# A two-block transformer in one program: single score steps, statistics spread over experts, weights folded later, V token by token

## The chip, the cores and the metric

The kernel runs on one core of a Trainium2 chip. The metric is the device time of one execution in microseconds (us). The engines are TensorE (PE; its weight loads are PEld), VectorE (DVE), ScalarE (ACT), GpSimd (POOL) and SyncE (SP), which issues most of the transfers. Each engine works through its own list of instructions in order, and semaphores tie the lists together.

## The reference

One sequence of 2048 tokens with 128 channels, in fp32, goes through six layers, each behind a layer norm and with a residual:

```
x = x + 0.5 * ffn0(norm(x))      # 8 experts, top 2, hidden 512, GELU
x = x + attn0(norm(x))           # 16 heads of 8, rotary part, causal softmax
x = x + 0.5 * ffn0(norm(x))
x = x + 0.5 * ffn1(norm(x))      # 16 experts, top 8, plus a shared one, hidden 128, SiLU
x = x + attn1(norm(x))           # one head of 128, rotary, full softmax
x = x + 0.5 * ffn1(norm(x))
```

Every expert is computed for every token and then weighted with its routing weight, zero for those not chosen.

## The kernel before, in words

The tokens stand in 16 tiles of 128, in 4 groups of 512. The program names its layers F0a, A0, F0b, F1a, A1 and F1b, and each engine has its list written out in this order. Most products keep fp32 precision by three matmuls on a high and a low part: `split3` (L504 on, its three matmuls are L506, L507 and L508). So every value that goes into a matmul is first copied as a high part by ScalarE, and VectorE subtracts that copy to get the low part.

**Feed-forward 0** (F0a, F0b). For each group and each of 8 experts `f0_pe` issues "up" (four blocks of three 512-column matmuls into four PSUM banks), then "down" of the expert before (12 matmuls). ScalarE does GELU (L822) and the high part `h_hi` (L827), VectorE the low part `h_lo` (L833), the scaling with the broadcast routing weights `cwb` (L841) and the sum (L849). VectorE's order within expert e is: `h_lo` of the first half, scaling of expert e-1, `h_lo` of the second half, sum of expert e-1. Into four places of this order (ahead of the scaling, behind it, behind the second `h_lo`, at the end) a tuple such as `F0_FIRST` puts so many steps each of a "prelude", the work for the next group: statistics of the layer norm (L453, L458, then twelve small operations L413 to L429), the normalised tokens `xn` (L476), the low part of the transposed tokens `xT_lo` (L502), the routing (L532 to L568) and a copy of the routing weights (L584). For the very first group the prelude holds the statistics of all three other groups at once. TensorE's parts of the prelude (transposes of the tokens L493, routing logits, transposes of the routing weights L575) come at the ends of experts 2, 3 and 6, ScalarE's (copy L498, exponential L541) at experts 3 and 4.

At the start the weights of the experts are loaded by SP, one expert at a time, and split into high and low parts by ScalarE and GpSimd (L759, L762). SP issues in program order: the weights of experts 0 to 4, the store and the first two broadcasts of routing weights (`cwd`, `cwb`, two experts each), the weights of experts 5 to 7, the loads for attention 0, then, when all weights are split, a store of 2 MB of split weights to DRAM (`w0d`, L1969), and behind it the other broadcasts.

Attention 0's small weights are multiplied out on TensorE during the first group (`a0_pe_weights`, 16 steps, L1075 and L1078, one behind each block of up of experts 4 to 7), and split by ScalarE and VectorE at the end of that group.

**Attention 0** (A0). Four quads of four heads. There are two streams: the row maxima (step MX: one matmul of up to 512 columns, L1327, and one VectorE reduction, L1462 or, with the mask, L1459) and, later, the scores (step S: matmul L1348, exponential on ScalarE L1436) and the values (L1297, 16 matmuls of two key tiles). `a0_steps` gives every step of every kind a position on one axis and sorts; each engine walks the same sorted list, with what it has to do of each step. The maxima of a quad and the scores of the quad before run beside each other. A key tile's scores for four heads were two steps, of two heads each, at the key tile's position and 0.48 times its width later; behind the second one of every other key tile the values follow. Maxima share four PSUM banks with the transposes, the scores have three banks of their own.

**Mixture layers** (F1a, F1b, `f1_pe` and its like). For each group 17 experts: gate, up and down products on TensorE, SiLU on ScalarE (L1001), the product with `cwb` on GpSimd (L937), the product with up on VectorE (L1042), high and low parts (L984, L1015). Preludes again go by tables: `PE_STEPS`, `ACT_STEPS`, `DVE_STEPS` with three places an expert (ahead of `hs_lo`, behind it, behind `hs`). In `inner_dve`, the prelude of group 1 holds the statistics of groups 2 and 3 as `rest`.

**Attention 1** (A1). `a1_*_prep` makes K and V of the four groups: K, its swapped form and V as products of the weights with the transposed tokens, three `split3` of 512 columns; V is copied by ScalarE and transposed back by TensorE (L1649, L1643). VectorE multiplies with the rotary tables (L1664, L1666), adds (`kf`, L1670), subtracts (`k_lo` L1676, `v_lo` L1678), and makes `xT_lo` and `xn` for the groups to come. After group 0's part stands the whole of the last group's statistics (`start_last`).

## Time and profile before

| what | us |
|---|---|
| median of 3 runs (1498.86 to 1501.35) | 1499.08 |
| the profiled execution | 1498.51 |
| its span, first to last instruction | 1496.6 |
| PE busy | 1395.3 (93%) |
| DVE busy | 1087.7 (73%) |
| ACT busy | 943.9 (63%) |
| POOL busy | 418.2 (28%) |

How to read the rows: each row of the order of time has the start, the duration, the engine, the line, the operation, what it writes and reads, its shape and its count; in brackets stands the idle time of the engine just before and what ended it. A matmul's end is modelled, so the distance of two starts says what it costs; a 512-column matmul at full clock is followed by the next after less than its printed duration. Idle time of an engine that nobody waits for costs nothing.

### The profile page before, as it was taken

To read this page: it belongs to the slowest core of one execution; us is meant where nothing else is said; L and a number is where in the kernel's file an instruction comes from. 1 tells how busy PE (TensorE), PEld (TensorE's weight loads), DVE (VectorE), ACT (ScalarE), POOL (GpSimd) and SP (SyncE) were. 2 spreads that over 40 slices of the span, in tenths; PEclk is the share of its full clock that TensorE was granted. 3 is DMA by queue.
4 is the path that set the end of the run, shared out by engine and by line. 5 is a ranking of instruction groups with operands and counts; after the bars stand their busy time and mean duration, and the time that the engine had idled before them with its cause. 6 is when DMAs were issued, how large, how long until landed. Compare 5 with 4: busy or idle time off the path is not lost. (4 is left out here: it accounts for less than half of the span.)

```text
span 1496.6 us, 21346 instructions
## 1 busy us (share of the span) xinstructions
PE 1395.3 (93%) x7180; PEld 1010.8 (68%) x7180; DVE 1087.7 (73%) x2559; ACT 943.9 (63%) x1641; POOL 418.2 (28%) x530
## 2 busy tenths in 40 slices
PE   5899997899999999999989999999997799989997
PEld 4678886555555555555558888777775588877776
DVE  6467687888877777777417677888787677868765
ACT  5468884356766767767768888745553455455554
POOL 6200002532252342421100000865552000025554
PEclk9899999899999999999999999999999899999999
DMA  5501010000000000000014111023321100022222
GB/s 156 145 29 51 35 57 1 1 0 2 1 1 1 1 1 1 1 1 1 1 40 174 57 43 43 30 113 114 114 93 57 42 15 15 8 86 95 105 114 85
DMA packets 24236, 72.25 MB, mean 48 GB/s; under 512 B 2624, under 2 KB 13120, under 8 KB 19584
## 3 DMA queue, kind: packets, MB, share of 16 engines
q1 hardware_dynamic: 23408, 70.86, 13.4%
q8 instruction: 57, 0.93, 0.2%
q14 instruction: 51, 0.42, 0.1%
q10 hardware_dynamic: 720, 0.04, 0.0%
HBM read 67.35 MB, written 3.54 MB: 47 GB/s over the span
## 5 line engine op out<-in xcount | busy, mean ns | idle before, releaser
L1462 DVE TENSOR_REDUCE mx<-ps 128x1 f32<-128x384 f32 (+2 forms) x384 | 218.1, 601 | 62.8 <-PE ps L1327 62.0
L1327 PE MATMUL ps<-kT_m,qT_m 128*128 128x512 f32 (+3 forms) x640 | 215.9, 407 | 10.3 <-POOL qT_m L1534 3.4
L822 ACT ACTIVATE h<-ps,b1T 128x512 f32<-128x512 f32 x256 | 167.1, 682 | 79.6 <-PE ps L508 67.7
L1436 ACT ACTIVATE prob<-ps 128x512 f32<-128x512 f32 (+1 forms) x320 | 161.7, 584 | 77.0 <-PE ps L1348 75.4
L833 DVE TENSOR_TENSOR h_lo<-h,h_hi 128x1024 fp32r<-128x1024 f32 x128 | 161.8, 1265 | 58.2 <-ACT h_hi L827 58.2
L1327 PEld LDWEIGHTS ps<-kT_m,qT_m 128*128 128x128 f32 x640 | 116.4, 192 | 98.2 <-DVE mx L1462 36.5
L1459 DVE CUSTOM_DVE_ANT_0 ps<-ps,maskw 128x512 f32<-128x512 f32 (+3 forms) x256 | 155.5, 623 | 29.8 <-PE ps L1327 29.3
L1436 ACT ACTIVATE probx<-ps 128x512 f32<-128x512 f32 (+2 forms) x320 | 135.5, 500 | 62.1 <-PE ps L1348 61.1
L984 ACT ACTIVATE hs_hi<-hs 128x512 fp32r<-128x512 f32 x136 | 85.9, 631 | 121.0 <-DVE hs L1042 120.9
L1015 DVE TENSOR_TENSOR hs_lo<-hs,hs_hi 128x512 fp32r<-128x512 f32 x136 | 110.6, 813 | 69.0 <-ACT hs_hi L984 66.9
L937 POOL TENSOR_TENSOR sgw<-sg,cwb1a 128x512 f32<-128x512 f32 x64 | 84.8, 1325 | 266.5 <-ACT sg L1001 258.4
L827 ACT ACTIVATE h_hi<-h 128x1024 fp32r<-128x1024 f32 x128 | 135.8, 1061 | 4.1
L1348 PE MATMUL ps<-qT_b,xT_hi 128*128 128x512 f32 (+3 forms) x384 | 120.5, 390 | 1.9 <-ACT probx L1436 1.3
L506 PE MATMUL ps<-xT_hi,M 128*128 128x512 f32 x272 | 111.2, 409 | 8.0 <-ACT sg L1001 7.7
L506 PE MATMUL ps<-xT_hi,W 128*128 128x512 f32 x256 | 109.3, 427 | 0.8 <-DVE x L1487 0.8
L506 PE MATMUL ps<-h_hi,W 128*128 128x512 f32 x256 | 102.6, 401 | 7.5 <-DVE h_lo L833 7.5
L508 PE MATMUL ps<-xT_hi,M 128*128 128x512 f32 x272 | 108.2, 398 | 0.0
L507 PE MATMUL ps<-xT_lo,M 128*128 128x512 f32 x272 | 107.6, 396 | 0.0
L937 POOL TENSOR_TENSOR sgw<-sg,cwb1b 128x512 f32<-128x512 f32 x64 | 88.9, 1393 | 65.6 <-ACT sg L1001 63.6
L507 PE MATMUL ps<-xT_lo,W 128*128 128x512 f32 x256 | 103.7, 405 | 0.0
L508 PE MATMUL ps<-xT_hi,W 128*128 128x512 f32 x256 | 103.7, 405 | 0.0
L508 PE MATMUL ps<-h_hi,W 128*128 128x512 f32 x256 | 101.0, 395 | 0.0
(234 smaller groups left out, 3021.4 us busy)
## 6 DMA issues: line engine op xcount, KB each, us to landing
cwb<-cwd SPq DMA_DIRECT2D x32, 512.0 KB, 3.6
cwb1a<-cwd SPq DMA_DIRECT2D x16, 1024.0 KB, 4.6
cwb1b<-cwd SPq DMA_DIRECT2D x16, 1024.0 KB, 4.6
wraw<-in_W SPq DMA_DIRECT2D x16, 256.0 KB, 3.4
m1raw<-in_m SPq DMA_DIRECT2D x1, 3264.0 KB, 13.2
w0d<-W SPq DMA_DIRECT2D x1, 2048.0 KB, 9.2
W<-w0d SPq DMA_DIRECT2D x1, 2048.0 KB, 9.5
tabq<-in_rope SPq DMA_DIRECT2D x8, 256.0 KB, 3.0
```

Of the source, the lines that this page charges most:

```text
L506: nc.tensor.matmul(o, w_hi, m_hi, start=start, stop=False)
L507: nc.tensor.matmul(o, w_hi, m_lo, start=False, stop=False)
L508: return nc.tensor.matmul(o, w_lo, m_hi, start=False, stop=stop)
L822: nc.scalar.activation(h[:, c, :], ps[:, c, :], ACT.Gelu, bias=b1T[:, e * CH + c:e * CH + c + 1]).then_inc(h_done, 1)
L827: nc.scalar.activation(h_hi[:, slot:slot + 2, :], h[:, c - 1:c + 1, :], ACT.Copy).then_inc(h_hi_done, 1)
L833: nc.vector.tensor_tensor(h_lo[:, slot:slot + 2, :], h[:, 2 * pair:2 * pair + 2, :], h_hi[:, slot:slot + 2, :], ALU.subtract).then_inc(h_l ...
L937: nc.gpsimd.tensor_tensor(sgw[:, j % 2, :], sg[:, (j + 1) % 3, :], cwb1[q % 2][:, j % CW1, :], ALU.mult).then_inc(sgw_done, 1)
L1327: nc.tensor.matmul(o, qT_m[:, g % 2, hd, t * P:(t + 1) * P], kT_m[:, k0:k1], start=True, stop=True).then_inc(mx_ps, 1)
L1348: nc.tensor.matmul(ps[:, a0_s_bank(quad, i), jd * P:], keys, queries[:, jd * P:], start=True, stop=True).then_inc(s0_ps, 1)
L1436: nc.scalar.activation(slots(quad, u, hd, hd + 1)[:, 0, jd * P:], ps[:, a0_s_bank(quad, i), jd * P:], ACT.Exp, scale=SCALE0).then_inc(exp0 ...
L1459: nc.vector.tensor_tensor_reduce(out=ps[:, bank, 0:w], in0=ps[:, bank, 0:w], in1=maskw[:, GW - w:], scale=1.0, scalar=NEG, op0=ALU.add, op ...
L1462: nc.vector.tensor_reduce(out=mx0[:, g % 2, t, hd, c:c + 1], in_=ps[:, bank, 0:w], axis=AX.X, op=ALU.max).then_inc(mx_done, 1)
```

## The change

1. F0a, group 0: VectorE's steps of the prelude are placed later and thinner (`F0_FIRST`); TensorE's come at the ends of experts 4, 5 and 7 (`PE_AT`), ScalarE's ahead of expert 5's first and expert 6's third GELU (`ACT_AT`). SP issues the second broadcast behind the weights of expert 5 instead of ahead of them. Attention 0's weights are multiplied and split in group 1 instead of group 0.
2. A0: a step S is one head instead of two; the four stand 0.24 of the width apart, and the causal step follows at 0.73 instead of 0.49.
3. Mixture layers, group 0: ten instead of four steps of `rest` come ahead of the routing, the others one at a time.
4. A1: V is made token by token, with the tokens as weights, straight into its final layout, and alternates between two banks; the copy and the transposes go. The sum `kf` and the low part `k_lo` move from VectorE to GpSimd, `kf` in two buffers. The tokens' transposes of the next group stand behind V on TensorE, their copy behind V's on ScalarE.

```diff
-            for _ in range(4 if rest else 0):
+            for _ in range((10 if kind else 4) if rest else 0):
...
-        DVE_STEPS = ({0: (0, 0, 1), 2: (0, 0, 1), 3: (0, 1, 1), 4: (0, 1, 1), 7: (0, 1, 1), 8: (1, 1, 1), 9: (1, 1, 1), 10: (1, 1, 0), 11: (1, 1, 0),
-                      12: (1, 1, 1), 13: (1, 1, 1), 14: (1, 1, 1)},
+        DVE_STEPS = ({0: (0, 0, 1), 2: (0, 0, 1), 3: (0, 1, 1), 4: (0, 1, 1), 5: (1, 1, 1), 6: (1, 1, 1), 7: (0, 1, 1), 8: (1, 1, 1), 9: (1, 1, 1),
+                      10: (1, 0, 0), 11: (0, 1, 0), 12: (0, 1, 0), 13: (0, 1, 0), 14: (0, 1, 1), 15: (0, 1, 0)},
...
-                if e in (2, 3, 6):
+                if e in PE_AT[u > 0]:
                     go_on(prelude)
...
-                if e == 3:
-                    go_on(prelude)
                 for c in range(CH):
-                    if e == 4 and c == 2:
+                    if (e, c) in ACT_AT[u > 0]:
                         go_on(prelude)
...
-        F0_FIRST = ((3, 3, 3, 3), (3, 3, 1, 0), (0, 0, 0, 1), (0, 0, 0, 2), (0, 0, 0, 1), (2, 2, 1, 1), (0, 0, 0, 1), (0, 0, 0, 0))
+        F0_FIRST = ((0, 0, 1, 1), (1, 1, 1, 1), (2, 2, 2, 2), (2, 2, 1, 0), (0, 0, 0, 0), (0, 0, 1, 0), (2, 0, 1, 2), (2, 2, 0, 1))
+        PE_AT = ((4, 5, 7), (2, 3, 6))
+        ACT_AT = (((5, 0), (6, 2)), ((3, 0), (4, 2)))
...
         def a0_pe_weights(pe):
             pe.wait_ge(a0w_loaded, 64)
+            if begun("A0"):
+                pe.wait_ge(x_done, 1)
...
-                        add(at, "S", g, kt, 0)
-                        add(at + 0.48 * min(4, 4 * g + 4 - kt), "S", g, kt, 1)
+                        for hd in range(4):
+                            add(at + 0.24 * hd * min(4, 4 * g + 4 - kt), "S", g, kt, hd)
                         if kt >= 4 * g:
-                            add(at + 0.49 * min(4, 4 * g + 4 - kt), "CAUSAL", g, kt)
+                            add(at + 0.73 * min(4, 4 * g + 4 - kt), "CAUSAL", g, kt)
...
         def a1_pe_prep(pe, n, g, last):
             pe.wait_ge(xT_done, n + g + 1)
             m = (xT_hi[:, ds(g * GW, GW)], xT_lo[:, ds(g * GW, GW)])
-            for bank, w in ((2, WV), (0, WK), (1, WKS)):
+            wait(pe, kr_done, 2 * g)
+            for bank, w in ((0, WK), (1, WKS)):
                 split3(pe, ps[:, bank, :], a1w_hi[:, w, :], a1w_lo[:, w, :], *m).then_inc(kv_ps, 1)
+            wait(pe, v1_done, g - 1)
+            for t in range(GT):
+                w = slice(g * GW + t * P, g * GW + (t + 1) * P)
+                done = split3(pe, ps[:, 2 + g % 2, t * P:(t + 1) * P], xT_hi[:, w], xT_lo[:, w], a1w_hi[:, WV, :], a1w_lo[:, WV, :])
+            done.then_inc(v_ps, 1)
             if not last:
                 pre_pe_xT(pe, n + g + 1)
-            pe.wait_ge(vT1_done, g + 1)
-            wait(pe, v1_done, g)
-            for t in range(GT):
-                done = nc.tensor.transpose(ps[:, 3, t * P:(t + 1) * P], vT1[:, t * P:(t + 1) * P], identf[:])
-            done.then_inc(v_ps, 1)
...
+        def a1_pool_prep(pool, g):
+
+            pool.wait_ge(kr_done, 2 * g + 2)
+            wait(pool, k1_hi_done, g - 1)
+            nc.gpsimd.tensor_tensor(kf[:, g % 2, :], kr1[:], kr2[:], ALU.add).then_inc(kf_done, 1)
+            pool.wait_ge(k1_hi_done, g + 1)
+            nc.gpsimd.tensor_tensor(k1_lo[:, ds(g * GW, GW)], kf[:, g % 2, :], k1_hi[:, ds(g * GW, GW)], ALU.subtract).then_inc(k1_done, 1)
...
                         f0_sp_spread(sp, 0, 0)
+                    if e == 6:
                         f0_sp_spread(sp, 0, 1)
...
-                    main(pe, 0, u, n, r, True, name in ("F0a", "F1a"), prelude_pe(pe, n + 1, r + 1, 1, k), *((a0_pe_weights(pe), ahead) if name in a0_along else ()))
+                    main(pe, 0, u, n, r, True, name in ("F0a", "F1a"), prelude_pe(pe, n + 1, r + 1, 1, k), *((None, ahead) if name == "F0a" else ()))
                     for g in range(1, GROUPS - 1):
-                        main(pe, g, u + g, n + g, r + g, False, False, prelude_pe(pe, n + g + 1, r + g + 1, g + 1, k))
+                        main(pe, g, u + g, n + g, r + g, False, False, prelude_pe(pe, n + g + 1, r + g + 1, g + 1, k),
+                             *((a0_pe_weights(pe),) if name in a0_along and g == 1 else ()))
```

## Rows read from the trace of the kernel before

**Rows 1.** Stretches of F0a and A0: length, busy (x) of PE, PEld, DVE, ACT, POOL, clock, DMA
```profile
0.00:239.90 239.90, 217.11 (x965) 172.65 (x965) 160.58 (x343) 167.46 (x219) 32.96 (x53) 0.96 0.23 74
239.90:779.00 539.10, 513.72 (x2964) 298.19 (x2962) 391.02 (x1067) 346.30 (x771) 171.04 (x311) 0.98 0.00 1
```

**Rows 2.** Order of time, TensorE, F0a; then stretches with the granted clock
```profile
14.08 0.38 PE L506 MATMUL ps<-gate_hi,xT_hi 128*128 128x8 f32 x1 [3.56 <-DVE xT_lo L502]
...
16.66 0.77 PE L506 MATMUL ps<-xT_hi,W 128*128 128x512 f32 x1
...
28.41 0.49 PE L506 MATMUL ps<-h_hi,W 128*128 128x512 f32 x1 [2.47 <-DVE h_lo L833]
...
38.90 0.65 PE L493 MATMUL ps<-identf,xn 128*128 128x128 f32 x4 [1.72 <-DVE xn L476]
...
50.77 1.03 PE L1075 MATMUL ps<-a0up,a0raw 64*128 64x12 f32 x4 [2.88 <-DMA rope<-in_rope]
...
74.57 0.40 PE L506 MATMUL ps<-xT_hi,W 128*128 128x512 f32 x1
...
81.10 0.50 PE L506 MATMUL ps<-h_hi,W 128*128 128x512 f32 x1
...
93.81 0.40 PE L506 MATMUL ps<-xT_hi,W 128*128 128x512 f32 x1
...
96.63 0.40 PE L506 MATMUL ps<-h_hi,W 128*128 128x512 f32 x1
...
30.04:33.02 2.98, 2.98 (x8) 2.34 (x7) 2.84 (x8) 1.64 (x3) 1.44 (x3) 0.50 0.68 215
50.77:63.70 12.93, 12.93 (x39) 10.04 (x40) 1.23 (x1) 6.97 (x8) 0.00 (x0) 0.50 0.31 125
```

**Rows 3.** GpSimd and SP in order of time, F0a; transfers: KB, us to landing
```profile
31.58 0.62 POOL L759 TENSOR_SCALAR W<-wraw 128x512 fp32r<-128x512 f32 x1 [4.74 <-DMA wraw<-in_W]
...
46.45 0.43 SPq L733 DMA_DIRECT2D cwb<-cwd  x1
...
cwb<-cwd SPq DMA_DIRECT2D x1, 512.0 KB, 10.0
```

**Rows 4.** Order of time, group 1 of F0a; ScalarE's table load in group 0
```profile
110.95 0.60 PE L493 MATMUL ps<-identf,xn 128*128 128x128 f32 x4
111.15 0.75 DVE L841 SCALAR_TENSOR_TENSOR ytmp<-ps,b2T,cwb 128x512 f32<-128x512 f32 x1 [1.11 <-PE ps L508]
111.82 1.22 DVE L833 TENSOR_TENSOR h_lo<-h,h_hi 128x1024 fp32r<-128x1024 f32 x1
...
55.62 1.28 ACT L541 ACT_TABLE_LOAD   x1
```

**Rows 5.** Waits, 300 to 700 us (us in total, times, longest); order of time, A0
```profile
DVE mx L1462 <- PE ps L1327: 59.9, 43, 2.3
...
PEld ps L1327 <- DVE mx L1462: 32.3, 78, 0.8
...
DVE ps L1459 <- PE ps L1327: 24.8, 22, 2.3
...
PEld ps L1327 <- DVE mx L1459: 16.5, 43, 0.8
...
L1327 PE MATMUL ps<-kT_m,qT_m 128*128 128x512 f32 (+3 forms) x553 | 182.8, 398 | 3.6 <-DVE mx L1462 1.3 <-DVE mx L1459 0.5 <-ACT qn_a L1416 0.3
...
474.70 0.64 PE L1297 MATMUL ps<-probx,vq 128*32 128x512 f32 x4
...
477.09 1.29 DVE L1462 TENSOR_REDUCE mx<-ps 128x1 f32<-128x512 f32 x2 [1.54 <-PE ps L1327]
```

**Rows 6.** Order of time, F1a, group 0
```profile
1010.73 1.29 POOL L937 TENSOR_TENSOR sgw<-sg,cwb1b 128x512 f32<-128x512 f32 x1 [1.34 <-ACT sg L1001]
1010.80 1.24 DVE L429 SCALAR_TENSOR_TENSOR nt<-nt 128x8 f32<-128x8 f32 x1
...
1017.97 0.47 PE L506 MATMUL ps<-xT_hi,M 128*128 128x512 f32 x1 [2.34 <-ACT sg L1001]
```

**Rows 7.** Order of time, A1, preparation
```profile
1151.21 0.68 DVE L1670 TENSOR_TENSOR kf<-kr 128x512 f32<-128x512 f32 x1
...
1159.67 0.79 PE L506 MATMUL ps<-xT_hi,a1w_hi 128*128 128x512 f32 x1 [4.77 <-DVE xT_lo L502]
...
1171.41 0.47 PE L506 MATMUL ps<-k_hi,q_hi 128*128 128x512 f32 x1 [2.75 <-DVE q_lo L1706]
```

More of the change, by code:

```diff
@@ L182, in program @@
             kr2 = sb("kr2", [P, GW], F32, s)
-            kf = sb("kf", [P, GW], F32, s)
-            vT1 = sb("vT1", [P, GW], F32, s)
+            kf = sb("kf", [P, 2, GW], F32, s)
         with ExitStack() as s:
@@ L324, in program @@
         v_ps = sem("v_ps")
-        vT1_done = sem("vT1_done")
         kr_done = sem("kr_done")
@@ L1235, in a0_steps @@
                     turn += 1
-                elif step[1:6] == (QUADS - 1, "S", GROUPS - 1, 0, 1):
+                elif step[1:6] == (QUADS - 1, "S", GROUPS - 1, 0, 2):
                     placed.append((step, None, (held[0], held[1])))
@@ L1334, in a0_pe_step @@
             elif kind == "S":
-                g, kt, half = args
+                g, kt, hd = args
                 jd, u = a0_jd(g, kt), a0_unit(g, kt)
-                if kt == 0 and half == 0:
+                if kt == 0 and hd == 0:
                     if quad == 0 and g == 0:
@@ L1340, in a0_pe_step @@
                     pe.wait_ge(bm_done, 8 * quad + 2 * g + 2)
-                if kt == 4 * g and half == 0:
+                if kt == 4 * g and hd == 0:
                     pe.wait_ge(kts_done, 4 * quad + g + 1)
-                for hd in (2 * half, 2 * half + 1):
-                    i = 4 * u + hd
-                    keys, queries = kT_s[:, kt * P:(kt + 1) * P], qT_b[g % 2][hd]
-                    apart = 4 if quad == QUADS - 1 and i >= LAST_S + 3 else 2
-                    pe.wait_ge(exp0_done, SS * quad + (i - apart if i > 2 else 0) + CREDIT)
-                    nc.tensor.matmul(ps[:, a0_s_bank(quad, i), jd * P:], keys, queries[:, jd * P:], start=True, stop=True).then_inc(s0_ps, 1)
-                if half and kt % 2 and kt > 1:
+                i = 4 * u + hd
+                keys, queries = kT_s[:, kt * P:(kt + 1) * P], qT_b[g % 2][hd]
+                apart = 4 if quad == QUADS - 1 and i >= LAST_S + 3 else 2
+                pe.wait_ge(exp0_done, SS * quad + (i - apart if i > 2 else 0) + CREDIT)
+                nc.tensor.matmul(ps[:, a0_s_bank(quad, i), jd * P:], keys, queries[:, jd * P:], start=True, stop=True).then_inc(s0_ps, 1)
+                if hd == 3 and kt % 2 and kt > 1:
                     a0_pe_values(pe, quad, g, kt - 3)
                     a0_pe_values(pe, quad, g, kt - 2)
-                elif half and kt == 1 and g:
+                elif hd == 3 and kt == 1 and g:
                     a0_pe_values(pe, quad, g - 1, 4 * g - 2)
@@ L1427, in a0_act_step @@
             elif kind == "S":
-                g, kt, half = args
+                g, kt, hd = args
                 jd, u = a0_jd(g, kt), a0_unit(g, kt)
                 wait(act, pv_ps, 40 * quad + u - 3 + RING)
-                if "F0a" in layers and quad == 0 and u == 2 and half == 0:
+                if "F0a" in layers and quad == 0 and u == 2 and hd == 0:
                     act.wait_ge(w0_saved, 16)
-                for hd in (2 * half, 2 * half + 1):
-                    i = 4 * u + hd
-                    act.wait_ge(s0_ps, SS * quad + i + 1)
-                    nc.scalar.activation(slots(quad, u, hd, hd + 1)[:, 0, jd * P:], ps[:, a0_s_bank(quad, i), jd * P:], ACT.Exp, scale=SCALE0).then_inc(exp0_done, 1)
-                if kt == 1 and g and half:
+                i = 4 * u + hd
+                act.wait_ge(s0_ps, SS * quad + i + 1)
+                nc.scalar.activation(slots(quad, u, hd, hd + 1)[:, 0, jd * P:], ps[:, a0_s_bank(quad, i), jd * P:], ACT.Exp, scale=SCALE0).then_inc(exp0_done, 1)
+                if kt == 1 and g and hd == 3:
                     a0_act_values(act, quad, g - 1)
@@ L1662, in a1_dve_prep @@
             dve.wait_ge(tabk_loaded, 16 * g + 16)
-            dve.wait_ge(kv_ps, 3 * g + 2)
+            wait(dve, kf_done, g)
+            dve.wait_ge(kv_ps, 2 * g + 1)
             nc.vector.tensor_tensor(kr1[:], ps[:, 0, :], tabk[:, 0, :], ALU.mult).then_inc(kr_done, 1)
-            dve.wait_ge(kv_ps, 3 * g + 3)
+            dve.wait_ge(kv_ps, 2 * g + 2)
             nc.vector.tensor_tensor(kr2[:], ps[:, 1, :], tabk[:, 1, :], ALU.mult).then_inc(kr_done, 1)
@@ L1668, in a1_dve_prep @@
                 pre_dve_xT(dve, n + g + 1, g + 1)
-            dve.wait_ge(kr_done, 2 * g + 2)
-            nc.vector.tensor_tensor(kf[:], kr1[:], kr2[:], ALU.add).then_inc(kf_done, 1)
             if g + 2 < GROUPS:
@@ L2028, in _ @@
                     a1_split_pool(pool)
+                if name == "A1":
+                    for g in range(GROUPS):
+                        a1_pool_prep(pool, g)
                 if kind == "F1":
@@ L2056, in _ @@
                         whole(ahead)
-                    main(act, 0, u, True, prelude_act(act, n + 1, r + 1, 1, k, bool(k)), *((a0_act_weights(act),) if name in a0_along else ()))
+                    main(act, 0, u, True, prelude_act(act, n + 1, r + 1, 1, k, bool(k)))
                     for g in range(1, GROUPS - 1):
-                        main(act, g, u + g, False, prelude_act(act, n + g + 1, r + g + 1, g + 1, k, bool(k)))
+                        main(act, g, u + g, False, prelude_act(act, n + g + 1, r + g + 1, g + 1, k, bool(k)),
+                             *((a0_act_weights(act),) if name in a0_along and g == 1 else ()))
                     main(act, 3, u + 3, False, next_act(act, name, n + 4, r + 4))
@@ L2092, in _ @@
                         else:
-                            main(dve, g, u + g, g == 0, preludes[g], *((a0_dve_weights(dve),) if g == 0 and name in a0_along else ()))
+                            main(dve, g, u + g, g == 0, preludes[g], *((a0_dve_weights(dve),) if g == 1 and name in a0_along else ()))
                     finish(dve, u + 3, 3, following)
```

15 lines of the change are left out of this document (5 added, 10 removed).

## The prediction

> **What bounds the kernel now.** I read the view of stretches first, one stretch per stage [rows 1]: TensorE is busy nearly everywhere, so the time is the sum of what TensorE issues, of the waits in front of it, and of the stretches at its lower clock. Then I took TensorE's order of time in the first feed-forward group [rows 2], the DMA and queue views behind one late transfer [rows 3], the same group one round later as a pattern of the steady state [rows 4], the view of waits and the order of time in attention 0 [rows 5], and the places where the mixture layers and attention 1 stand still [rows 6, 7]. A busy TensorE in attention 0 isn't a full one: VectorE there waits 59.9 + 24.8 = 84.7 us in 400 us for TensorE, 65 times, 1.3 us each [rows 5], and one such wait, 1.54 us, stands right behind a block of values that began at 474.70. The profiled execution took 1498.51 us, 0.57 below the median of the three runs; the sum is made against it.
>
> **Feed-forward 0, group 0: statistics spread, weights moved.** Removed: the wait of 2.47 for h_lo, 1.72 for the normalised tokens, 2.88 for the last of attention 0's loads, together 7.07; and two stretches at half clock, 2.98 and 12.93 us [rows 2]. At clock 0.50 of the record (the level of 1.2 GHz) half of such a stretch is loss, 8.0. Sum 15.0. The sixteen weight steps only move: four of them cost the difference of 74.57 to 81.10 (6.53) and 93.81 to 96.63 (2.82), 3.7 at full clock [rows 2], in group 1 as in group 0. Their two ScalarE copies and two VectorE subtractions go along with them, to the end of group 1, where they stand as they stood before; the wait for the first residual is met long before expert 4. Their loads keep their place on SP. That part costs nothing; without group 1's slack in VectorE it would cost the two subtractions.
>
> What comes instead, three waits. (a) The logits. In the new order VectorE's xT_lo stands behind h_lo of expert 5, that behind the scaling of expert 4, and TensorE asks for xT_lo at the end of the same expert 5. One round of the steady state shows the order of events: down ends and the transposes begin at 110.95, the scaling starts at 111.15, h_lo at 111.82 and takes 1.22 [rows 4]; so even an undisturbed xT_lo comes some 2.7 late. The scaling also needs the second pair of broadcast routing weights, which stands on SP behind the store of W0: issued at 46.45, 10.0 to land, so 56.45 [rows 3]. The broadcast that moves behind expert 5's weights takes one of two large transfers out of the way of a load that GpSimd waited 4.74 for [rows 3]; I give the whole queue (seventh and eighth experts, attention 0's loads, the store) 2 us for that, between 0 and 4.74, nearer the low end since the loads themselves stay. That is 54.4. Behind VectorE's wait for it stand the second half of h_lo of expert 5, which TensorE needs only after expert 6's up, and xT_lo. With scaling 0.75, h_lo 1.22 [rows 4] and a 512-column subtraction of 0.68 like [rows 7]'s, logits start at 57.0. TensorE is there at about 50: eleven halves of an expert at 2.82 from 16.66 [rows 2] are 31, and some 2 for the opening. Wait 7.0, and about 2.7 at the lower clock behind it, by the stretch of 2.98 behind a wait of 2.47 and the logits at 14.08 to 16.66, which took 2.6 [rows 2]. (b) The exponential now comes ahead of ScalarE's third GELU of expert 6, while its input stands on VectorE behind h_lo of the same expert. ScalarE holds 1.22 for that and two table loads of 1.28 [rows 4]; about 1.5 reaches TensorE. (c) The transposes of the routing weights come at the end of expert 7, their input behind the scaling of expert 6, which itself waits for that expert's end: 0.75 [rows 4] and, as an estimate, as much again for the small operations behind it and the signals, 1.7 in all, and 0.5 for the clock. Sum 13.4. **Gain 1.6**, between -3 and +10 (none of (a) beyond 2.7).
>
> **Attention 0: scores one by one.** Nothing is added or removed; 320 pairs of scores become 640 single steps. Listing the positions that the function gives, in the stretch where both streams run: 65 blocks of values; 47 of them stand as maximum, score, score, values, maximum, and 46 will stand as maximum, score, values, maximum. Neighbouring maxima fall from 315 to 127. VectorE sees the block of values as a gap that one score shortens: 2.82 / 12 = 0.235 [rows 2]. VectorE has no slack but this gap: it waits only for TensorE's maxima [rows 5], and TensorE's weight loads wait for VectorE's banks 32.3 + 16.5 us in 121 places. So 47 x 0.235 = **11.0 gained**. Bounds: 65 x 0.235 = 15.3, and 0 if TensorE's slots decide; I take 11.0, since the VectorE rows name TensorE alone. GpSimd's causal step moves with the last score; ScalarE's steps are the same in number. The transpose of outputs stands one score nearer its copy, with several positions to spare.
>
> **Mixture layers, group 0 (twice).** The second batch of statistics no longer runs three operations an expert at the end. One such operation of four values took 1.24, as long as the GpSimd product it fell on (1010.73, 1.29), and TensorE stood 2.34 at 1017.97 [rows 6]. The new places lie in front of the product's consumer, where GpSimd has ended. One, ahead of expert 6's product, still falls on GpSimd behind ScalarE's table loads: I charge 0.7, between 0 and 1.24. **Gain 2 x (2.34 - 0.7) = 3.3**, between 2 and 4.7.
>
> **Attention 1's preparation.** Off VectorE go kf and k_lo, 2 x 0.68 a group [rows 7]; on GpSimd each becomes one of 1.29 [rows 6]. Four transposes and a copy of V go; V's twelve 128-column matmuls replace three of 512. The long wait is 4.77 at 1159.67 for xT_lo [rows 7], and the statistics of the last group stand in VectorE's queue ahead of it, before and after. VectorE's two saved operations ahead of it, 1.4, are given back, since the next tokens' transposes now stand behind V and ScalarE's copy of V: about 1.2. At the end scores may start about 0.9 before 1171.41, but their fourth part waits for k_lo through two GpSimd operations, 1.2 longer than on VectorE. GpSimd has nothing else queued until the second mixture layer. I take **0**, between -3 and +2. SP's table loads follow the same products as before.
>
> A 2-input operation on GpSimd beside VectorE is where a rule speaks against the change: the Trainium skill, "SBUF — State Buffer", "Who interferes with whom", says that the port pair which VectorE shares with GpSimd is an exclusive lock for the whole instruction. By that rule kf and k_lo could hold VectorE's normalisation for a whole GpSimd operation each; the trace agrees with it in the 1.24 above, and the sum would be 3 us higher.
>
> **Sum.** 1.6 + 11.0 + 3.3 + 0 = 15.9; 1498.5 - 15.9 = **1482.6**.
>
> **The rivals.** *Attention 0 gains nothing*: the change does not do there what it seems to, because TensorE's slots, not VectorE's gap, set the pace; 513.72 of 539.10 us busy [rows 1] speaks for it, the 84.7 of VectorE against. 1498.5 - 4.9 = 1493.6. *The opening gives all*: the broadcast lands before it is needed, and (a) shrinks to its order: about 10 more, 1472.6; the 10.0 to land speaks against. *The port*: in attention 1 VectorE's normalisations and the small statistics run beside kf and k_lo and lose one GpSimd operation of 1.29 in two groups, 3 in all with the clock: 1485.6. The 1.24 speaks for it; that most GpSimd operations there fall beside PSUM reads speaks against. *Slower*: in attention 0 a score that stood behind another now stands behind a maximum that may wait for VectorE, and starves ScalarE. Maxima directly in front of a score rise from 255 to 459; 121 waits among the 553 maxima in the 400 us, 48.8 / 121 = 0.40 each [rows 5], give 204 x 0.22 x 0.40 = 18 lost where 11 was gained: 1511.6. It decides from 4.9 / 204 = 0.024 us an added place. Against it: the bank that a maximum waits for is freed sooner when maxima come singly.
>
> **How the numbers follow.** Forecast 0.42, attention 0 nothing 0.17, opening all 0.14, port 0.14, slower 0.13. The slower case is left out of the range, as are the ends of the others: 1472 to 1497; the forecast's own range, one term at a time at its bounds, is 1474 to 1494. A difference of 0.2%, 3 us, is about what a measurement of this kernel tells from none. The first, third and fourth case are faster by more, and most of the second: 0.77. Same 0.09, slower 0.14.
>
> **What would show it.** Right: group 1 begins near 77, with a wait for xT_lo of about 7 in front of logits at 57 and one of under 2 in front of cwpad's transposes; no L1075 at half clock; attention 0 some 11 shorter, VectorE's wait behind a block of values near 1.3 rather than 1.54; no wait of 2.34 in the mixture layers; attention 1's wait near 4.77 still there. Wrong: attention 0 as long as 539 or longer, a broadcast that lands before 50, or scores of attention 1 that begin later than the sum of the earlier gains allows.

## The result, and the profile after

The changed kernel takes 1491.86 us (median of 20 runs, 1485.83 to 1499.49) against 1500.22 (20 runs, 1497.83 to 1505.18): ratio 0.9946, 95% interval 0.9934 to 0.9958, which is 8.1 us at 1500. The forecast was 15.9. So it is faster by 0.5%, half of what was forecast. The profiled execution took 1491.53, and its span is 1489.8 against 1496.6, 6.8 shorter.

The view of stretches of the changed kernel, the two stages that answer to [rows 1]:

```profile
0.00:239.60 239.60, 216.45 (x963) 171.84 (x964) 162.22 (x343) 167.48 (x219) 32.92 (x53) 0.98 0.24 74
239.60:770.90 531.30, 507.14 (x2964) 303.24 (x2963) 394.61 (x1068) 348.71 (x771) 171.34 (x311) 0.98 0.00 1
```

The opening is as long as before (239.60 against 239.90); attention 0 is 7.8 shorter (531.30 against 539.10). That is the whole gain: 8.1 by the end of attention 0, of the 6.8 that the whole span is shorter, so what comes after it loses 1.3.

**The opening.** TensorE's three waits in order of time, and the granted clock (the column after the busy times) behind two of them:

```profile
41.93 0.50 PE L504 MATMUL ps<-h_hi,W 128*128 128x512 f32 x1 [2.33 <-DVE h_lo L829]
...
59.79 0.27 PE L504 MATMUL ps<-gate_hi,xT_hi 128*128 128x8 f32 x1 [2.58 <-DVE xT_lo L500]
...
78.02 0.66 PE L573 MATMUL ps<-identf,cwpad 128*128 128x128 f32 x4 [2.34 <-DVE cwpad L566]
...
42.00:47.00 5.00, 5.00 (x15) 3.98 (x16) 4.93 (x6) 2.30 (x3) 3.93 (x4) 0.66 0.88 175
60.00:67.00 7.00, 7.00 (x24) 5.99 (x24) 0.35 (x2) 2.47 (x4) 0.00 (x0) 0.51 0.00 0
```

Of the three waits of [rows 2] that were to go, 1.72 and 2.88 are gone and 2.47 has become 0.58 (at 27.85). Others have come: 2.58 for the logits (7.0 forecast), 2.34 for the routing weights (1.7 forecast), and 2.33 for h_lo at 42, which was not foreseen. VectorE and GpSimd ahead of that one, then VectorE's scaling ahead of the logits, and the broadcast of routing weights that this scaling needs, issued at 46.33 (KB, us to landing):

```profile
35.83 1.25 DVE L411 TENSOR_SCALAR nt<-mv 128x12 f32<-128x12 f32 x1
...
37.12 0.56 DVE L414 TENSOR_SCALAR nt<-nt 128x12 int32<-128x12 int32 x1
...
38.20 2.52 POOL L760 TENSOR_TENSOR W<-wraw,W 128x512 fp32r<-128x512 f32 x2
38.24 1.28 DVE L417 TENSOR_SCALAR nt<-nt 128x12 int32<-128x12 int32 x1
39.56 1.18 DVE L421 TENSOR_TENSOR nt<-nt 128x12 f32<-128x12 f32 x1
40.67 1.21 DVE L829 TENSOR_TENSOR h_lo<-h,h_hi 128x1024 fp32r<-128x1024 f32 x1
...
57.25 0.75 DVE L837 SCALAR_TENSOR_TENSOR ytmp<-ps,b2T,cwb 128x512 f32<-128x512 f32 x1 [1.12 <-PE ps L506]
...
cwb<-cwd SPq DMA_DIRECT2D x1, 512.0 KB, 10.7
```

Four operations of twelve values each take 0.56 to 1.28, and h_lo stands behind them. The scaling waits for TensorE, but the broadcast was hardly earlier: it landed at 57.0 (46.33 + 10.7), not at 54.4 as forecast, and the product to be scaled was there at 57.2. It does not show as a wait only because TensorE, which the forecast has in front of the logits at about 50, comes there at 57.2 (59.79 - 2.58).

**Attention 0.** Waits from 300 to 700 us, as in [rows 5]; then places in order of time; then the stretch behind the first of them:

```profile
DVE mx L1460 <- PE ps L1327: 44.9, 39, 2.0
DVE ps L1457 <- PE ps L1327: 28.9, 27, 2.9
...
PEld ps L1327 <- DVE mx L1460: 38.3, 87, 0.8
...
PEld ps L1327 <- DVE mx L1457: 20.4, 53, 0.8
...
290.12 0.66 PE L1327 MATMUL ps<-kT_m,qT_m 128*128 128x384 f32 x1 [2.73 <-DVE mx L1457]
...
316.31 0.60 ACT L1434 ACTIVATE probx<-ps 128x512 f32<-128x512 f32 x1 [0.44 <-PE ps L1347]
...
473.86 0.69 DVE L1460 TENSOR_REDUCE mx<-ps 128x1 f32<-128x512 f32 x1 [1.31 <-PE ps L1327]
...
710.50 1.16 ACT L1434 ACTIVATE probx<-ps 128x512 f32<-128x512 f32 x2
...
288.00:296.00 8.00, 5.88 (x21) 5.42 (x21) 6.07 (x18) 2.90 (x7) 3.91 (x7) 0.57 0.01 3
```

The same two exponentials in the kernel before:

```profile
315.09 0.60 ACT L1436 ACTIVATE probx<-ps 128x512 f32<-128x512 f32 x1 [0.49 <-PE ps L1348]
...
719.71 1.16 ACT L1436 ACTIVATE probx<-ps 128x512 f32<-128x512 f32 x2
```

At the place in [rows 5], VectorE's wait behind a block of values is 1.31 where it was 1.54: one score less, as forecast. Its waits for TensorE sum to 73.8 in these 400 us (84.7 before), and TensorE's weight loads wait 58.7 for its banks (48.8). Between the two exponentials the kernel gains 10.4: from 1.22 behind (316.31 - 315.09) to 9.21 ahead (719.71 - 710.50). Ahead of them it loses 1.5, as the opening had ended 0.3 ahead: TensorE stands 2.73 at 290, and its clock from 288 to 296 is 0.57. By the end of attention 0 the lead is 8.1, so 1.1 goes behind the last of these rows.

**Mixture layer, end of group 0.** VectorE, GpSimd and TensorE in order of time, and the stretch behind:

```profile
1004.08 1.52 POOL L935 TENSOR_TENSOR sgw<-sg,cwb1b 128x512 f32<-128x512 f32 x1 [0.18 <-ACT sg L999]
...
1004.36 1.26 DVE L427 SCALAR_TENSOR_TENSOR nt<-nt 128x8 f32<-128x8 f32 x1
...
1005.54 0.68 DVE L1040 TENSOR_TENSOR hs<-sgw,ps 128x512 f32<-128x512 f32 x1
...
1009.58 0.77 PE L504 MATMUL ps<-xT_hi,M 128*128 128x512 f32 x1 [2.34 <-ACT sg L999]
...
1010.00:1015.00 5.00, 5.00 (x15) 3.96 (x15) 4.17 (x9) 2.21 (x4) 0.90 (x1) 0.50 0.57 210
```

The wait of 2.34 of [rows 6] is still there, now with half clock behind it (full clock before), and the same wait stands in the second layer. One statistics operation, in front of expert 13's product (1005.54), ends with GpSimd's instruction (1005.62 and 1005.60).

**Attention 1's preparation.** TensorE's waits, which answer to [rows 7]:

```profile
1153.59 0.79 PE L504 MATMUL ps<-xT_hi,a1w_hi 128*128 128x512 f32 x1 [3.18 <-DVE xT_lo L500]
...
1167.74 0.50 PE L504 MATMUL ps<-k_hi,q_hi 128*128 128x512 f32 x1 [0.74 <-POOL k_lo L1681]
```

The long wait falls from 4.77 to 3.18, an earlier one of 0.98 grows to 1.44, and the scores wait 0.74 for GpSimd's low part where they waited 2.75 for VectorE. The stretch is as long as before all the same: from the transposes that end the mixture layer to the second batch of scores 33.30 (1138.75 to 1172.05) against 33.31 (1144.62 to 1177.93), at a mean granted clock of 0.75 against 0.86.

### The profile page after: what moved, and what is told of

It is laid out like the page before. It is cut to its first block and busy times, and to the rows that moved or that the text cites. A ratio compares the mean times of both kernels' runs of the same rounds, so it can differ in the third digit from the quotient of the medians.

```text
span 1489.8 us, 21698 instructions
## 1 busy us (share of the span) xinstructions
PE 1392.0 (93%) x7200; PEld 1018.4 (68%) x7200; DVE 1087.9 (73%) x2551; ACT 944.0 (63%) x1637; POOL 428.4 (29%) x538
## 5 line engine op out<-in xcount | busy, mean ns | idle before, releaser
L1327 PE MATMUL ps<-kT_m,qT_m 128*128 128x512 f32 (+3 forms) x640 | 240.5, 407 | 11.4 <-DVE mx L1457 4.0
L1327 PEld LDWEIGHTS ps<-kT_m,qT_m 128*128 128x128 f32 x640 | 120.7, 193 | 97.2 <-DVE mx L1460 40.7
L1434 ACT ACTIVATE probx<-ps 128x512 f32<-128x512 f32 (+2 forms) x320 | 138.5, 502 | 53.9 <-PE ps L1347 51.5
L1347 PE MATMUL ps<-qT_b,xT_hi 128*128 128x512 f32 (+3 forms) x384 | 139.2, 388 | 1.2 <-ACT probx L1434 0.5
L504 PE MATMUL ps<-h_hi,W 128*128 128x512 f32 x256 | 102.5, 400 | 8.3 <-DVE h_lo L829 8.3
L505 PE MATMUL ps<-h_lo,W 128*128 128x512 f32 x256 | 100.8, 394 | 0.0
```

The costliest lines, as they stand in the source:

```text
L504: nc.tensor.matmul(o, w_hi, m_hi, start=start, stop=False)
L505: nc.tensor.matmul(o, w_hi, m_lo, start=False, stop=False)
L1327: nc.tensor.matmul(o, qT_m[:, g % 2, hd, t * P:(t + 1) * P], kT_m[:, k0:k1], start=True, stop=True).then_inc(mx_ps, 1)
L1347: nc.tensor.matmul(ps[:, a0_s_bank(quad, i), jd * P:], keys, queries[:, jd * P:], start=True, stop=True).then_inc(s0_ps, 1)
L1434: nc.scalar.activation(slots(quad, u, hd, hd + 1)[:, 0, jd * P:], ps[:, a0_s_bank(quad, i), jd * P:], ACT.Exp, scale=SCALE0).then_inc(exp0 ...
```

## The experiments

Ratios are to the kernel before, run beside each; 0.001 is 1.5 us.

### Each part alone

Attention 0: the diff's lines in the placing of the steps and in the three S branches. Weights: the wait for x_done, and TensorE's, ScalarE's and VectorE's folding handed to group 1. Statistics (called the spread below): F0_FIRST, the places of transposes, logits and routing, and the second broadcast. Mixture layers: the diff's first two places, the number of `rest` steps and `DVE_STEPS`. Attention 1: the diff's lines in the preparation.

> The kernel before with attention 0's scores placed one by one and nothing else. Theory: what attention 0 gives is a gain that grows evenly along its 640 exponentials (10.6 us between the tenth and the last in the changed kernel), and the 1.5 us lost at its beginning, where TensorE waits 2.73 for a maximum at 290 and runs at the lower clock behind it, belongs to the same order of steps: the exponentials' lead over before ends between 9 and 10.5, and the time is 1490 to 1491.5. Rival: the lost 1.5 us comes from what stands ahead of attention 0 (the changed opening), so the beginning is as before, the lead ends near 10.7, and the time is 1489.5 or less. Second rival: the gain is shared with another part, and the lead ends under 7.

Measured: 1493.24, ratio 0.9946 (0.9928 to 0.9965). The loss at the start is there too: the exponential of 315.09 stands at 318.04, 2.95 later, where the opening of this kernel had ended 1.5 later. So it belongs to this part.

> The kernel before with attention 0's weight steps folded in group 1, and nothing else changed. Theory: the wait of 2.88 for attention 0's last load and the half clock from 50 to 64 (6.8 us lost) both go, nothing comes for them, and the sixteen steps cost in group 1 what they cost in group 0: 8 to 10 us faster, 1490 to 1492. Rival: the half clock comes back behind another wait (h_lo at 28.41 or the normalised tokens at 38.90), and the steps cost more in group 1: faster by 3 or less.

Measured: 1493.19, ratio 0.9948 (0.9928 to 0.9968). The last residual of the opening (the last addition to `x`) in this kernel, and the stretch that ran at half clock in [rows 2]:

```profile
230.19 0.68 DVE L853 SCALAR_TENSOR_TENSOR x<-ps,x 128x512 f32<-128x512 f32 x1
...
48.00:66.00 18.00, 18.00 (x80) 14.24 (x79) 14.65 (x34) 17.00 (x23) 0.00 (x0) 1.00 0.52 184
```

The same residual in the changed kernel, then in the kernel before:

```profile
239.94 0.68 DVE L849 SCALAR_TENSOR_TENSOR x<-ps,x 128x512 f32<-128x512 f32 x1
...
240.20 0.68 DVE L853 SCALAR_TENSOR_TENSOR x<-ps,x 128x512 f32<-128x512 f32 x1
```

With the weights alone the opening ends at 230.2, 10.0 earlier than before; with the statistics as well at 239.9. The spread takes back 9.7, all of it in group 0, whose residual stands at 88.5 and 98.25. There TensorE's waits behind 20 us sum to 4.4 with the weights alone (2.40 for h_lo, 1.96 for the tokens) and to 8.0 in the changed kernel, and the clocks of 0.66 from 42 to 47 and 0.51 from 60 to 67 cost some 5 more (1.7 and 3.4). Of the three long waits only that of 2.33 stands behind operations that GpSimd held up.

> The kernel before with the opening's statistics spread over experts (with the later places of transposes, logits and routing and the later broadcast), and attention 0's weights still folded in group 0. Theory: small statistics of 0.17 us become 0.5 to 1.3 each, since they now fall on GpSimd's splitting of weights instead of on its wait for a load, and the waits that come for those removed (2.3 at 42, 2.6 at 60, 2.3 at 78) are as large: the opening ends no earlier than before and, with the weights' load wait unchanged, the time is 1499 to 1505. Rival: the spread itself gains and the weights' move loses, which gives 1492 to 1497.

Measured: 1517.57, ratio 1.0106 (1.0089 to 1.0123): worse than expected. The weight steps keep their place at expert 4 while transposes and logits leave the place ahead of them, so TensorE comes earlier and stands 7.27 for attention 0's last load. That part of the loss is the combination's, not the spread's own; neither the theory nor its rival had it.

> The kernel before with the mixture layers' statistics in the new places and nothing else. Theory: one statistics operation in front of expert 13's product still falls on a GpSimd product and takes 1.26 instead of 0.16, and that alone brings back the wait of 2.34 at the boundary to group 1, so nothing is gained: 1499 to 1503, the upper end where TensorE's clock falls behind the wait. Rival: the new places do gain 2 to 4, and it was the shifted attention 0 that lost them: 1496 to 1498.

Measured: 1503.81, ratio 1.0010 (0.9994 to 1.0025), no difference clear of noise; the wait is 2.33.

> The kernel before with attention 1's new preparation and nothing else. Theory: VectorE's saved operations shorten the long wait from 4.77 to 3.2, the wait for the first scores on GpSimd's low part is 0.7 instead of 2.75 on VectorE's, but V's twelve short matmuls and the lower clock around the waits take it back: preparation as long as before within 1, the time 1499 to 1502. Rival: the port; VectorE's normalisations run beside GpSimd's products and the time is 1503 or more. Third: it gains, 1498 or less.

Measured: 1499.80, ratio 0.9994 (0.9981 to 1.0006); long wait 3.15, last wait 0.72; from the transposes to the second batch of scores 33.33. No sign of the port's 1.3 a group.

### The wait in the mixture layers

One operation moved by one place (f1_slot13), and all sixteen moved ahead of expert 6, nine of them where VectorE waits for ScalarE (f1_free):

```diff
-13: (0, 1, 0), 14: (0, 1, 1), 15: (0, 1, 0)}
+13: (0, 0, 1), 14: (0, 1, 1), 15: (0, 1, 0)}
```

```diff
-for _ in range((10 if kind else 4) if rest else 0):
+for _ in range((16 if kind else 4) if rest else 0):
...
-6: (1, 1, 1), ... 11: (0, 1, 0), 12: (0, 1, 0), 13: (0, 1, 0), 14: (0, 1, 1), 15: (0, 1, 0)}
+6: (9, 0, 0), ...}
```

> The changed kernel with one statistics operation a mixture layer moved by one place: from in front of expert 13's product to behind it. Theory: that operation, 1.26 us under GpSimd's product, is what makes TensorE stand 2.34 at the boundary to group 1; the wait falls to 0.4 to 0.9 in both layers and the time falls by 3 to 5.5 (1.5 to 2 a layer, and the half clock behind the wait in the first, 1.7 to 2.7): 1486.5 to 1489. Rival: the wait belongs to the boundary itself (the load of the last four experts' weights, ScalarE's copy of the routing weights), stays at 2.3, and the time stays at 1491 to 1493.

Measured: 1486.37, ratio 0.9915 (0.9889 to 0.9941), against 0.9946 (0.9934 to 0.9958) of the changed kernel: the intervals overlap a little, so its time alone does not settle it. In order of time, f1_slot13:

```profile
1003.01 0.67 DVE L1040 TENSOR_TENSOR hs<-sgw,ps 128x512 f32<-128x512 f32 x1
1003.61 0.65 DVE L427 SCALAR_TENSOR_TENSOR nt<-nt 128x8 f32<-128x8 f32 x1
...
1007.04 0.48 PE L504 MATMUL ps<-xT_hi,M 128*128 128x512 f32 x1 [1.48 <-ACT sg L999]
```

> The changed kernel with all sixteen operations of the second batch of statistics ahead of expert 6's place, the last nine in a row where VectorE waits 2.31 us for ScalarE anyway. Theory: as above for the wait of 2.34, and the 1.25 of one operation in front of expert 6's product goes too, so the waits of 0.71 and 0.27 in the first group fall to 0.7 together: 3.5 to 6.5 faster than the changed kernel, 1485.5 to 1488.5. Rival: nine operations in a row, some 0.2 each, end after ScalarE's table load and make expert 5's low part late: a wait of 0.5 to 1.5 comes earlier in the group, and the gain is under 2.

Measured: 1487.12, ratio 0.9894 (0.9873 to 0.9915), clear of the changed kernel's. In order of time, f1_free:

```profile
989.83 0.17 DVE L417 TENSOR_SCALAR nt<-nt 128x8 int32<-128x8 int32 x1
...
991.64 0.17 DVE L427 SCALAR_TENSOR_TENSOR nt<-nt 128x8 f32<-128x8 f32 x1
...
1012.74 0.48 PE L504 MATMUL ps<-xT_hi,M 128*128 128x512 f32 x1 [1.06 <-ACT sg L999]
```

The operation that moved still takes 0.65 beside GpSimd's product, but it now stands behind VectorE's product, and TensorE's wait falls by 0.86; with all of them where GpSimd is idle, each takes 0.17 and the wait falls by 1.28, about the 1.26 that the one operation took. The 0.4 to 0.9 that the theory gave is not reached: 1.48 stays in the one run and 1.06 in the other (1.10 in its second layer). ScalarE's copy of the routing weights stands ahead of its gate function there, as the rival said; no run moves it, so the cause of this remainder is open.

### The opening's statistics

no_stats is the changed kernel with the spread undone; no_stats_f1_free has f1_free's placing too. stats_late moves the twelve small operations of the spread behind GpSimd's splits:

```diff
-F0_FIRST = ((0, 0, 1, 1), (1, 1, 1, 1), (2, 2, 2, 2), (2, 2, 1, 0), (0, 0, 0, 0), ...
+F0_FIRST = ((0, 0, 1, 1), (1, 1, 1, 1), (0, 0, 0, 0), (0, 0, 6, 6), (1, 0, 0, 0), ...
```

> The changed kernel without the spread of the opening's statistics: the opening's statistics, transposes, logits, routing and broadcast stand as before, attention 0's weights stay in group 1. Theory: the weights' move gives 8 to 10 and the spread takes them back, so this kernel is 7 to 10 us faster than the changed one: 1482 to 1485. Rival: the two overlap in the changed kernel (the spread costs only where the weights stand in group 0, as the wait of 7.27 there suggests), and the time is 1489 to 1492.

Measured: 1486.63, ratio 0.9887 (0.9863 to 0.9912). The spread costs 0.0059, or 8.9 us; the time is nearer the theory's range than the rival's.

> The changed kernel with both repairs: the opening's statistics as before, and the mixture layers' second statistics all ahead of expert 6. Theory: the two are independent, so their gains add: the changed kernel's ratio of 0.9946 less 0.0059 (no spread) less 0.0052 (mixture layers) gives 0.9835, 1475 to 1478. Rival: both gains were partly the same stretches at the lower clock, and what one takes away the clock takes back elsewhere: 1482 to 1486.

Measured: 1480.20, ratio 0.9853 (0.9835 to 0.9872): between the theory and its rival, 0.0018 short of the sum.

> The changed kernel with the opening's twelve small statistics operations moved from experts 2 and 3 to the end of expert 3, when GpSimd has split its last weights or nearly so. Theory: they took up to 1.28 each because of GpSimd's products beside them; behind them they take some 0.2, at most three of them more, and the wait of 2.33 for h_lo at 42 falls under 0.6; the waits of 2.6 at 60 and 2.3 at 78 stay. The opening ends 2 to 5 us earlier than in the changed kernel (237 against 239.9 for the last residual), the time 1487 to 1490. Rival: the wait at 42 is one for ScalarE's high part or for TensorE's own order, and stays within 0.5 of 2.3.

Measured: 1497.64, ratio 0.9965 (0.9945 to 0.9986): not the 2 to 5 us below the changed kernel that were expected; the two intervals overlap. VectorE, GpSimd and TensorE in order of time, stats_late:

```profile
40.85 4.51 POOL L760 TENSOR_TENSOR W<-wraw,W 128x512 fp32r<-128x512 f32 x2
...
44.12 1.27 DVE L411 TENSOR_SCALAR nt<-mv 128x12 f32<-128x12 f32 x1
45.42 0.55 DVE L414 TENSOR_SCALAR nt<-nt 128x12 int32<-128x12 int32 x1
46.01 0.55 DVE L417 TENSOR_SCALAR nt<-nt 128x12 int32<-128x12 int32 x1
46.59 1.23 DVE L421 TENSOR_TENSOR nt<-nt 128x12 f32<-128x12 f32 x1
47.85 1.19 DVE L424 SCALAR_TENSOR_TENSOR nt<-nt 128x12 f32<-128x12 f32 x1
49.07 0.17 DVE L427 SCALAR_TENSOR_TENSOR nt<-nt 128x12 f32<-128x12 f32 x1
...
45.32 1.21 POOL L757 TENSOR_SCALAR W<-wraw 128x512 fp32r<-128x512 f32 x2
46.49 2.52 POOL L760 TENSOR_TENSOR W<-wraw,W 128x512 fp32r<-128x512 f32 x2
...
53.18 1.11 PE L491 MATMUL ps<-identf,xn 128*128 128x128 f32 x4 [5.44 <-DVE xn L474]
```

This shows what sets the length of these operations. GpSimd's instructions end at 45.36, 45.93, 46.53, 47.75 and 49.01 (a row of x2 halved); VectorE's five small operations end at 45.39, 45.97, 46.56, 47.82 and 49.04; the sixth, with GpSimd idle, takes 0.17. The wait for h_lo at 42 is gone, as the theory says. But GpSimd ended at 49, not near 45, and the normalised tokens came too late: 5.44. The cause of the wait at 42 was right; that removing it would gain time was not.

### Attention 0's beginning, and a later opening

```diff
-add(at + 0.24 * hd * ..., "S", g, kt, hd)
+add(at + 0.24 * (hd // 2 * 2 if quad == 0 and g == 0 else hd) * ..., "S", g, kt, hd)
```

> The kernel with both repairs, with the scores of the first quad's first group in pairs again and all others one by one. Theory: the 1.5 us lost at attention 0's beginning are the wait of 2.7 for a maximum and the half clock behind it, which the one-by-one order of the first sixteen scores brings; with pairs there the wait is 1.2, the half clock at 288 to 296 goes, and the exponentials' lead over the same kernel without it is 1 to 2: 1 to 2 faster. Rival: the half clock follows from something else (the masks, the projections), and the beginning stays as it is: same within 0.5.

Measured: 1479.10, ratio 0.9843 (0.9820 to 0.9866), the same as 0.9853 within the intervals. The wait falls from 2.71 to 1.18, as expected, but nothing of it reaches the exponentials: the first maxima stand 1.21 earlier than in the kernel without pairs (259.87 against 261.08), the exponential that stands at 316.31 in the changed kernel only 0.98 earlier (312.24 against 313.22). So the rival holds, and what costs the 1.5 at the beginning stays open.

```diff
-if e in (2, 3, 6):
+if e in ((2, 3, 6) if u else (3, 4, 7)):
...
-F0_FIRST = ((3, 3, 3, 3), (3, 3, 1, 0), (0, 0, 0, 1), (0, 0, 0, 2), (0, 0, 0, 1), (2, 2, 1, 1), (0, 0, 0, 1), (0, 0, 0, 0))
+F0_FIRST = ((3, 0, 6, 3), (3, 3, 1, 0), (0, 0, 0, 0), (0, 0, 0, 1), (0, 0, 0, 2), (0, 0, 0, 1), (2, 2, 1, 1), (0, 0, 0, 1))
```

> The kernel with both repairs, with the first group's transposes, logits and routing one expert later than before, and half of the first h_lo ahead of the aggregates. Theory: the wait of 1.9 for the normalised tokens goes, since GpSimd's products stretch their normalisation to 3.7 and one expert more covers it; the wait of 2.4 for h_lo falls to 1 to 2; nothing comes for them but up to 1 in front of the routing weights' transposes: 1.5 to 3 faster than without. Rival: the routing then comes too late for the first group's end, TensorE waits 2 or more in front of the transposes at the end of expert 7 or for the broadcast in group 1: same or slower.

Measured: 1475.59, ratio 0.9828 (0.9811 to 0.9844); the interval overlaps with that of the kernel without it, 0.9853. The wait for the tokens is gone, and waits for h_lo of 1.88 and 1.52 have come: so its worth is not shown.

### What lowers the clock in the weight steps

The forecast put the half clock of the weight steps down to the wait ahead of them. But of nine profiles with the steps in group 1 from expert 4 on, six show it there as well, with no wait ahead; the changed kernel's profile is one of the other three. First the steps begin at expert 5, two a chunk in expert 7 (weights_from_5); then they are single and spread out (weights_even), both also with the pairs above:

```diff
-if e >= 4:
-    go_on(weights)
+if e >= 5:
+    go_on(weights, 2 if e == 7 else 1)
```

```diff
-    go_on(weights, 2 if e == 7 else 1)
+    go_on(weights)
...
     f0_pe_down(pe, u, e - 1)
+    if e >= 4:
+        go_on(weights)
```

> The kernel of the later opening, with attention 0's sixteen weight steps of group 1 begun one expert later (experts 5 and 6 one a chunk, expert 7 two a chunk), so that an expert of long matmuls lies between the logits and the first step. Theory: the lower clock that 6 of 9 profiles show for 14 us from the first weight steps of group 1 on comes where the logits' twelve short matmuls and the steps' short ones follow each other; apart, it doesn't come: the granted clock is 1.00 from the logits to the end of group 1, group 1 takes 62 to 63 between the two first residuals instead of 68.6, and the time is 3 to 6 below the later opening's, 1470 to 1473. Rival: the steps' short matmuls do it alone; the half clock begins with expert 5's first steps instead, or with expert 7's double ones, and the time is within 2 of 1475.6.

> As weights_from_5, with the first quad's first group of scores in pairs as well. Theory: a second look at the clock of group 1 (1.00 if the theory holds; a drop in either look speaks for the rival), and attention 0's beginning 0.3 to 1 earlier: 1469 to 1473. Rival: the drop is there, 1474 to 1477.

Measured: 1479.04, ratio 0.9855 (0.9832 to 0.9878), and 1479.27, ratio 0.9856 (0.9834 to 0.9879): both above what theory and rival gave.

> The kernel of the later opening with the sixteen weight steps of group 1 one at a time and never next to the logits: one behind each down product of experts 4 to 7's places, one a chunk in experts 5 to 7. Theory: it is short matmuls close together that bring the lower clock (the logits and the first step, or two steps a chunk, as the half clock from 124 to 138 of the run before shows), not the steps as such: full clock through group 1, 62 to 63 between the first two residuals, and some 4 below the run before, 1472 to 1476. Rival: any sixteen such steps bring it in most executions; 67 to 69 between the residuals, 1476 to 1481.

> The same with the first quad's first group of scores in pairs: a second look. Theory: full clock through group 1, 1471 to 1475. Rival: the drop, 1476 to 1480.

Measured: 1476.31, ratio 0.9840 (0.9821 to 0.9860), and 1472.82, ratio 0.9815 (0.9797 to 0.9833): the first on the border of theory and rival, the second as the theory says. Stretches of group 1, first no_stats_f1_free, where the steps follow the logits:

```profile
97.00:111.00 14.00, 14.00 (x41) 10.54 (x41) 1.42 (x2) 7.10 (x9) 0.00 (x0) 0.51 0.00 0
```

then weights_from_5 (single steps, then double ones):

```profile
101.00:120.00 19.00, 19.00 (x99) 14.42 (x99) 9.03 (x25) 12.36 (x16) 0.00 (x0) 1.00 0.09 29
124.00:138.00 14.00, 14.00 (x49) 11.58 (x49) 1.23 (x1) 4.50 (x7) 0.00 (x0) 0.51 0.12 39
```

and weights_even_pairs (all single):

```profile
96.00:126.00 30.00, 30.00 (x158) 22.93 (x157) 13.64 (x33) 18.26 (x24) 0.00 (x0) 1.00 0.06 19
```

TensorE is busy without a gap in all four. In no_stats_f1_free half clock begins with the first steps after the logits, with three long matmuls between the two; in both weights_from_5 kernels it begins behind two steps in one chunk (a block of up); in both weights_even kernels, with single steps apart from the logits, the clock is full. What the drop costs is shown: with the steps from expert 4 on, group 1 takes 62.5 between its residuals in the three profiles at full clock and 68.6 in the six with the drop, and 62.4 in weights_even_pairs, so about 6. What brings it is not: the same order of steps ran at full clock in three profiles of nine, so two more at full clock can be chance. Nor do the times decide it, as weights_even's 0.9840 is no better than the 0.9828 (0.9811 to 0.9844) of opening_later, which differs only in the place of the steps. Both weights_from_5 runs fell in expert 7, as the rival allowed; the theory of the logits alone was too narrow. weights_even_pairs is the fastest kernel of the study, 26.5 us below the one before (1499.35 beside it), though its interval overlaps with opening_later's.

## Why the prediction was right or wrong

**The failed step is the mixture layers' term**, a gain of 3.3 forecast, a loss of 1.5 measured alone (from a loss of 3.8 to a gain of 0.9), 4.8 of the 7.8 us that are missing. The sentence that failed is "The new places lie in front of the product's consumer, where GpSimd has ended." GpSimd begins its next product when ScalarE's gate function is there; at expert 13 that is before VectorE comes to the place (1004.08 against 1004.36). The charge of 0.7 was made for expert 6, where the operation takes 1.25 and TensorE waits 0.27; none was made for expert 13. And the wait was read off the wrong operation. The one of 1.24 at 1010.80 in [rows 6] is gone from that place, and the wait is as long as it was; the kernel before has another, in front of expert 13's product, the very place that the change keeps:

```profile
1012.20 1.79 POOL L937 TENSOR_TENSOR sgw<-sg,cwb1b 128x512 f32<-128x512 f32 x1 [0.19 <-ACT sg L1001]
...
1012.76 1.26 DVE L426 SCALAR_TENSOR_TENSOR nt<-nt 128x8 f32<-128x8 f32 x1
1013.94 0.67 DVE L1042 TENSOR_TENSOR hs<-sgw,ps 128x512 f32<-128x512 f32 x1
```

This one ends at 1014.02, GpSimd's product at 1013.99. Its counterpart in the changed kernel, moved by one place, takes 0.86 out of the wait, and with all such operations moved 1.28 goes.

**Attention 0** was right in mechanism and nearly in size: 11.0 forecast, 10.4 measured between the two exponentials, by VectorE's gap behind the values, 1.54 to 1.31. That gap is shown at one place, and the sum of such waits fell by 10.9. Alone the part gave 8.1 (5.3 to 10.8). The rest is lost at the beginning, in front of the first of the two rows, and at the end; the forecast had counted only the stretch in which both streams run. Neither the rival in which it gains nothing nor the slower one came true: maxima alone do wait more for a bank (58.7 against 48.8), but VectorE waits less.

**The opening** came out near its sum, 0.3 against 1.6, but not by its terms, so that is luck. It is two changes that cancel: the weights' move alone gives 10.0 in the trace (7.8 timed), the spread takes 9.7 (8.9). Term (a) was 2.58, not 7.0, and not because the broadcast was early: it landed at 57.0, later than the 54.4 of the forecast. What failed is "TensorE is there at about 50": it came at 57.2, held up by the wait of 2.33 and by lower clock, and "even an undisturbed xT_lo comes some 2.7 late" was then all that was left to see. Term (b) doesn't show. Term (c) was 2.34 for 1.7. The wait of 2.33 the forecast did not have: spread over experts, the statistics fall on GpSimd's splits. The row for that was at hand for the mixture layers (1.24 in [rows 6]), and not carried over. It is a part of the 9.7, not the whole: stats_late has no such wait and is no faster. "That part costs nothing", of the weights' move, holds only where the clock stays: group 1 takes 62.5 in the run of the weights alone, but 68.6 in no_stats with the same order of steps, and in six of nine profiles.

**Attention 1** was right in its number: the forecast was 0, and alone the part gave 0.9 (-0.9 to +2.9). In part that is luck: the long wait was to stay near 4.77 and fell to 3.18, and what took this back is the lower clock (0.75 against 0.86), which the forecast did not have. The wait of the scores' fourth part for k_lo came as forecast. The rival of the port did not come true there. The Trainium skill, "SBUF — State Buffer", "Who interferes with whom", says that a VectorE instruction with two inputs in SBUF contends with a GpSimd instruction that reads SBUF, and that the first holds the pair to its end. The trace agrees, to 0.1 us, in the rows of stats_late: L421 and L424 end with GpSimd's instructions, and so do L411, L414 and L417, which read one tensor. This was weighed for attention 1, where it cost nothing measurable; at expert 13, where it decided, and in the opening, where it cost the wait of 2.33, the sum was made without it.

In changes of time, the parts alone and the spread (by no_stats) sum to -6.4 (-8.1 - 7.8 + 8.9 + 1.5 - 0.9), against -8.1 for the whole, each uncertain by 2 to 4.

## What to carry to other kernels

Where VectorE's small operations can be put anywhere, look at GpSimd's rows, not at VectorE's gaps: here an operation cost what was left of GpSimd's instruction (up to 1.28 us against 0.17), and it cost the chain only in front of what others waited for. And look for every row that could be the cause of a wait before pricing one: here the second of two was it. Split a change into its parts before believing a sum near zero: two of the parts were worth 8 to 10 us each, with opposite signs. Price a stage's beginning and end apart from its steady state.

## What the runs showed of the hardware

Not expected: twelve values on VectorE take 0.17 us with GpSimd idle and up to 1.28 beside one of its instructions. And TensorE's granted clock fell from 1.00 to 0.5, the level of 1.2 GHz, in a stretch of 14 us in which the engine never stood still. Ahead of the fall it had issued the logits' twelve short matmuls and, with three long ones between, the first weight steps of six short ones each, or two steps in one chunk. In three of nine profiles the first of these orders ran at 1.00 throughout, and with single steps apart from the logits both profiles did; what decides it stays open. The changed kernel's spread, 1485.83 to 1499.49, is partly the clock's: its mean granted clock is 0.98 in the two fastest runs and 0.97 in the two slowest, but also 0.97 in a run of 1491.53.
